# Two window attentions of a four-layer network: turned products of P and V, and new orders of the engines

## The edit

In the first attention, keys and values of a tile go into a ring of four slots. One VectorE operation per head adds the mask to the scores, writes them to SBUF and takes their extreme (the sign of q is turned, so it is a minimum). P is divided by its sums before it is turned, V is now the stationary operand, and its product with P comes out turned, two heads in the two column halves of the array; the turn of the output is gone. The tile loop is written out, and the engines go through rounds that hold work of up to three tiles.

In the deep attention, P is divided by its sums on VectorE, turned by TensorE, and copied by ScalarE (before: VectorE's block turn). V goes into a layout by windows through ten copies of a tile by DMA (before: two), and the products come out turned, four quarters of the array at a time, with 64 keys in one pass. The sum of the two parts of q moves from VectorE to GpSimd. The floor of the squared norm is now the maximum over a pair whose second element is constant. Rounds hold work of tiles k-1 to k+2.

```diff
+            def sims(n, r):
+                if not a_inside(n):
+                    return
+                if r == 0:
+                    pe.wait_ge(a_q, n + 1)
+                    pe.wait_ge(a_k, n + 1)
+                if r == 1:
+                    pe.wait_ge(a_v, n + 1)
+                if r >= 2:
+                    pe.wait_ge(a_max, 4 * n + r - 1)
+                lo = score_banks(r)
+                first, second = a_slots(n)
+                for c in range(2):
+                    for e in range(2):
+                        rows_ = slice(64 * e, 64 * e + 64)
+                        ins = nc.tensor.matmul(ps[:, lo + e, 256 * c:256 * c + 256], A_q[rows_, 2 * r + c, :],
+                                               A_k[rows_, 2 * r + c, first:second + 1:second - first, :], start=True, stop=True)
+                ins.then_inc(a_sim, 1)
+            def turn_p(n, r):
+                if not a_inside(n):
+                    return
+                pe.wait_ge(a_scaled, 4 * n + r + 1)
+                if n or r:
+                    pe.wait_ge(a_pT, 4 * n + r)
+                for j in range(4):
+                    for s in range(2):
+                        ins = nc.tensor.transpose(banks(0, 2)[:, (2 * j + s) * P:(2 * j + s + 1) * P],
+                                                  A_p[:, r % 2, j, s * P:(s + 1) * P], ident[:, :])
+                ins.then_inc(a_pT_ps, 1)
+            def pv(n, r):
+                if not a_inside(n):
+                    return
+                pe.wait_ge(a_pT, 4 * n + r + 1)
+                if r == 0:
+                    pe.wait_ge(a_v, n + 1)
+                    if n + 1 < T:
+                        pe.wait_ge(a_k, n + 2)
+                    if n:
+                        pe.wait_ge(a_z, n)
+                slots = a_slots(n)
+                for c in range(2):
+                    for s in range(2):
+                        for e in range(2):
+                            h = 4 * r + 2 * c + e
+                            ins = nc.tensor.matmul(banks(2, 2)[64 * e:64 * e + 64, (2 * r + c) * P:(2 * r + c + 1) * P],
+                                                   A_v[:, slots[s], DH * h:DH * h + DH], A_pTb[:, r % 2, 2 * e + c, s, :],
+                                                   start=(s == 0), stop=(s == 1))
+                ins.then_inc(a_pv, 1)
...
+            def step(k):
+                sims(k, 0)
+                turn_p(k - 1, 3)
+                sims(k, 1)
+                pv(k - 1, 2)
+                sims(k, 2)
+                pv(k - 1, 3)
+                sims(k, 3)
+                turn_p(k, 0)
+                project_out(k - 1)
+                turn_p(k, 1)
+                keys(k + 1)
+                queries(k + 1)
+                vals(k + 1)
+                pv(k, 0)
+                turn_p(k, 2)
+                pv(k, 1)
...
+            def probabilities(n, r):
+                if not a_inside(n):
+                    return
+                act.wait_ge(a_max, 4 * n + r + 1)
+                for j in range(4):
+                    at = 4 * r + j
+                    ins = nc.scalar.activation(A_p[:, r % 2, j, :], A_p[:, r % 2, j, :], ACT.Exp,
+                                               bias=A_nmx[:, at:at + 1], scale=-1.0, accum_out=A_rs[:, at:at + 1])
+                ins.then_inc(a_p, 1)
...
+            def step(k):
+                keep_turned(k - 1, 3)
+                probabilities(k, 0)
+                probabilities(k, 1)
+                keep_out(k - 1)
+                probabilities(k, 2)
+                keep_keys(k + 1)
+                probabilities(k, 3)
+                keep_queries(k + 1)
+                keep_values(k + 1)
...
+                lo = score_banks(r)
+                mask = mask_odd[:, :] if n % RING else mask_even[:, n % TB // 2, :]
+                for j in range(4):
+                    at = 4 * r + j
+                    ins = nc.vector.tensor_tensor_reduce(A_p[:, r % 2, j, :], mask, ps[:, lo + j // 2, 256 * (j % 2):256 * (j % 2) + 256],
+                                                         1.0, 3.0e38, ALU.add, ALU.min, A_nmx[:, at:at + 1])
+                ins.then_inc(a_max, 1)
+            def normalise(n, r):
+                if not a_inside(n):
+                    return
+                dve.wait_ge(a_p, 4 * n + r + 1)
+                nc.vector.reciprocal(A_rden[:, 4 * r:4 * r + 4], A_rs[:, 4 * r:4 * r + 4]).then_inc(a_rden, 1)
+                dve.wait_ge(a_rden, 4 * n + r + 1)
+                nc.vector.tensor_tensor(A_p[:, r % 2], A_p[:, r % 2], A_rden[:, 4 * r:4 * r + 4, None].to_broadcast([P, 4, 256]),
+                                        ALU.mult).then_inc(a_scaled, 1)
...
+            def step(k):
+                masked_min(k, 0)
+                masked_min(k, 1)
+                normalise(k, 0)
+                normalise(k, 1)
+                evac(k, 0)
+                residual(k - 1)
+                masked_min(k, 2)
+                masked_min(k, 3)
+                evac(k, 1)
+                normalise(k, 2)
+                normalise(k, 3)
+                evac(k, 2)
...
+        def rounds(step):
+            for k in range(-2, T + 1):
+                step(k)
...
+                    for g in range(2):
+                        load(D_vw[64 * g + WIN:64 * g + 64, u, 0, :], D_v[0:WIN, u, g, :], d_vw[u])
+                        for w in range(1, NQ):
+                            load(D_vw[64 * g:64 * g + 64, u, w, :], D_v[WIN * (w - 1):WIN * (w + 1), u, g, :], d_vw[u])
...
+                def step(k):
+                    next_window(k)
+                    windows(k + 1)
...
+                def add_queries(n):
+                    if not inside(n):
+                        return
+                    pool.wait_ge(d_rot_q, T * l + n + 1)
+                    nc.gpsimd.tensor_tensor(out=D_qk[:, 0, :], in0=D_t1[:, 0, :], in1=D_t2[:, 0, :], op=ALU.add).then_inc(d_q, 1)
...
+                def step(k):
+                    add_keys(k + 1)
+                    add_queries(k + 1)
+                    copy_out(k - 1)
+                    norm_queries(k + 1)
+                    norm_keys(k + 2)
...
+                def turn_p(n, e):
+                    if not inside(n):
+                        return
+                    pe.wait_ge(d_scaled, 2 * (T * l + n) + e + 1)
+                    for j in range(PAIRS // 2):
+                        at = 512 * e + P * j
+                        ins = nc.tensor.transpose(ps[:, 6 + e, P * j:P * j + P], D_p[:, at:at + P], ident[:, :])
+                    ins.then_inc(d_pT_ps, 1)
+                def values(n):
+                    if not inside(n):
+                        return
                     m = T * l + n
-                    if part == 0:
-                        pe.wait_ge(d_pT, 2 * m + e + 1)
-                        if e == 0:
-                            pe.wait_ge(d_vb, 32 * (m + 1))
-                        apart(pe)
-                    for c in range(PAIRS // 2 * part, PAIRS // 2 * part + PAIRS // 2):
-                        h = 2 * c + e
+                    pe.wait_ge(d_pT, 2 * m + 2)
+                    pe.wait_ge(d_vw[n % 2], 64 * T * l + 128 * (n // 2 + 1))
+                    if n:
+                        pe.wait_ge(d_vnext[(n - 1) % 2], 16 * T * l + 32 * ((n - 1) // 2 + 1))
+                        pe.wait_ge(d_xT, m)
+                    if n + 1 < T:
+                        pe.wait_ge(d_v, m + 2)
+                    apart(pe)
+                    for j in range(PAIRS // 2):
                         for w in range(NQ):
-                            at = slice(WIN * w, WIN * w + WIN)
-                            for k, v in enumerate((D_vb, D_v)):
-                                ins = nc.tensor.matmul(ps[at, 6 + e, DH * c:DH * c + DH], D_pT[at, e, c, k, :],
-                                                       v[at, u, DH * h:DH * h + DH], start=(k == 0), stop=(k == 1))
-                    if part:
-                        ins.then_inc(d_pv, 1)
-                def turn_out(n):
-                    pe.wait_ge(d_o, T * l + n + 1)
-                    for c in range(PAIRS):
-                        ins = nc.tensor.transpose(banks(4, 2)[:, c * P:(c + 1) * P], D_o[:, c * P:(c + 1) * P], ident[:, :])
+                            for e in range(2):
+                                for g in range(2):
+                                    key = slice(64 * g, 64 * g + 64)
+                                    d = (2 * j + e) * DH
+                                    ins = nc.tensor.matmul(ps[64 * e:64 * e + 64, 4 + g, P * j + WIN * w:P * j + WIN * w + WIN],
+                                                           D_vw[key, n % 2, w, d:d + DH], D_pT[key, e, j, WIN * w:WIN * w + WIN],
+                                                           start=True, stop=True)
                     ins.then_inc(d_oT_ps, 1)
...
+                def step(k):
+                    scores(k, 0)
```

(207 more changed lines are left out.)

390 lines of the change are left out of this document (163 added, 227 removed).

## The computation

```python
x = norm(x + attention0(x))    # layer norm, 16 heads of 64; windows of 128 keys, each with the one before
x = norm(x + ffn0(x))
x = norm(x + topk_attention(x))
x = norm(x + deep(x))          # 6 times an attention with windows of 32, and a gated FFN

# attention0, by window:  mask = (q < k) | (q > k + 128) | (k < 0)
sim  = (q * 64 ** -0.5) @ [k_prev, k_cur].T
attn = softmax(where(mask, -max, sim)); out = (attn @ [v_prev, v_cur]) @ w_out

# deep, attention of a layer: tokens shifted by one in half of the channels, then
q, k, v = split(x @ Wqkv)
q, k = rope(l2norm(q) * q_scale), rope(l2norm(k) * k_scale)
attn = softmax(where(mask, -max, 8 * q @ [k_prev, k_cur].T))    # windows of 32
x = (attn @ [v_prev, v_cur]) @ Wo + x
```

## The kernel as it stood

| what | value |
|---|---|
| time, median of 3 runs | 6181.21 us (6179.16 to 6193.03) |
| the profiled execution: its time, its span | 6177.86 us, 6176.1 us |
| granted TensorE clock, mean | 0.93 |
| busy: TensorE, VectorE, ScalarE, GpSimd | 5245.8, 3873.2, 3212.9, 1801.5 us |
| chain that ended last: VectorE, TensorE, issue, ScalarE | 32%, 24%, 14%, 13% |
| L335, first attention, P by V, 300 to 800 us | 1216 passes, 64 a tile: 19 tiles, so 26.3 us a tile |
| L1248, deep, row maximum of a half, 1400 to 1900 us | 46 operations, 2 a tile: 23 tiles, so 21.7 us a tile |
| L969, deep, P by V | 49152 passes, 256 a tile in 6 x 32 tiles |
| L1128, deep, exponentials | 1202.6 us for 3072 of 64 columns, 16 a tile |

### One profiled run, no edit

The page is one execution under the profiler, slowest core; times in us unless marked ns, Lnnn a source line. Parts: engine busy times, 40 slices in busy tenths (PEclk is TensorE's granted clock), DMA queues, the critical chain, the costliest instruction groups (busy, mean ns, idle before and its releaser), DMA issues.

```text
span 6176.1 us, 216239 instructions
## 1 busy us (share of the span) xinstructions
PE 5245.8 (85%) x94075; PEld 3810.3 (62%) x94075; DVE 3873.2 (63%) x6314; ACT 3212.9 (52%) x9540; POOL 1801.5 (29%) x1025
## 2 busy tenths in 40 slices
PE   6999987768888888888888887888888888888886
PEld 5777774446666566665666665666656666566664
DVE  3444446567676577775777756777657676576775
ACT  3444433345555455554655545555555555455552
POOL 0000000033333333332333323333233333333332
PEclk9999998989999999999999999999999999999998
DMA  1000000010000000000000001000000001000001
GB/s 44 0 0 0 0 14 0 0 32 27 27 27 27 29 27 27 27 27 26 27 27 27 26 26 30 27 27 27 30 23 27 27 27 37 16 27 27 27 27 45
DMA packets 69375, 144.78 MB, mean 23 GB/s; under 512 B 16604, under 2 KB 40864, under 8 KB 67360
## 3 DMA queue, kind: packets, MB, share of 16 engines
q1 hardware_dynamic: 68512, 131.95, 7.3%
HBM read 27.06 MB, written 4.19 MB: 5 GB/s over the span
## 4 chain that ended last, share of the span: by engine, by line
DVE 32%; PE 24%; issue 14%; ACT 13%; POOL 0%; ACTq 0%; DVEq 0%; DMA 0%; POOLq 0%; SPq 0%
ACT arena L1128 9%; PE ps L936 8%; DVE arena L1218 7%; DVE arena L1213 7%; DVE arena L1211 4%; DVE arena L1212 4%; PE ps L951 3%; ACT arena L1106 3%; PE ps L977 3%; DVE arena L1241 3%; DVE arena L1248 2%; PE ps L1088 2%; PE ps L1073 2%; PE ps L1074 2%; ACT arena L1118 1%
## 5 line engine op out<-in xcount | busy, mean ns | idle before, releaser
L1128 ACT ACTIVATE arena<-ps,arena 128x64 f32<-128x64 f32 x3072 | 1202.6, 433 | 264.1 <-DVE arena L1252 264.1
L929 PE MATMUL ps<-Wqkv,XS 128*128 128x512 f32 x2304 | 1207.5, 635 | 25.3 <-DVEq L136 22.5
L936 PE MATMUL ps<-ident,arena 128*128 128x128 f32 x3072 | 576.0, 357 | 509.3 <-DVE arena L1241 504.7
L969 PEld LDWEIGHTS ps<-arena 32*32 32x32 f32 x49152 | 766.1, 105 | 349.6 <-issue 347.5
L969 PE MATMUL ps<-arena 32*32 32x64 f32 x49152 | 860.0, 217 | 69.7 <-DVE arena L1258 34.9
L1248 DVE TENSOR_REDUCE arena<-ps 128x8 f32<-128x512 f32 x384 | 265.6, 692 | 977.8 <-PE ps L951 977.8
L936 PEld LDWEIGHTS ps<-ident,arena 128*128 128x128 f32 x3072 | 484.8, 185 | 570.7 <-DVE arena L1241 539.5
L865 POOL COPY X<-arena 128x128 f32<-128x128 f32 x192 | 55.6, 290 | 2537.8 <-DVE arena L1278 2537.8
L1128 ACT ACTIVATION_READ_ACCUMULATOR arena<-ps,arena 128x1 f32 x3072 | 716.7, 233 | 0.0
L1116 ACT COPY arena<-ps 128x1024 f32<-128x1024 f32 x192 | 194.6, 1013 | 976.4 <-PE ps L936 976.4
L855 POOL TENSOR_TENSOR arena<-arena,half 128x16 f32<-128x16 f32 x192 | 556.8, 2900 | 157.8 <-DVE arena L1222 157.8
(11 more groups left out here) (184 smaller groups left out, 8096.6 us busy)
## 6 DMA issues: line engine op xcount, KB each, us to landing
arena<-arena SPq DMA_DIRECT2D x192, 384.0 KB, 3.5
arena<-arena SPq DMA_DIRECT2D x192, 128.0 KB, 3.4
Wqkv<-in_L_ffn_Wqkv SPq DMA_DIRECT2D x7, 1536.0 KB, 6.5
Wo<-in_L_ffn_Wo SPq DMA_DIRECT2D x7, 512.0 KB, 6.9
X<-in_L_attn_x SPq DMA_DIRECT2D x4, 512.0 KB, 6.2
out_x<-X SPq DMA_DIRECT2D x8, 256.0 KB, 2.3
out_x<-arena SPq DMA_DIRECT2D x8, 256.0 KB, 2.3
W<-in_L_ffn_W SPq DMA_DIRECT2D x6, 341.0 KB
```

The source lines that it names most:

```text
L929: ins = nc.tensor.matmul(ps[:, 2 * j + c, :], XS[:, n * P:n * P + P], Wqkv[:, at], start=True, stop=True)
L936: ins = nc.tensor.transpose(banks(2 * j, 2)[:, c * P:(c + 1) * P], D_qk[:, j, c * P:(c + 1) * P], ident[:, :])
L969: ins = nc.tensor.matmul(ps[at, 6 + e, DH * c:DH * c + DH], D_pT[at, e, c, k, :], v[at, u, DH * h:DH * h + DH], start=(k == 0), stop=(k == 1))
L1128: ins = nc.scalar.activation(D_p[:, 64 * at:64 * at + 64], ps[:, 6 + e, 64 * c:64 * c + 64], ACT.Exp, bias=D_bias[:, at:at + 1], scale=D_r ...
```

## Timing with the edit

Change in run time: -21.0%.

The kernel took 4887.88 us (median of 4 runs, 4884.68 to 4900.16) against 6186.59 us before (4 runs): 0.7905 of the time, with a 95% interval of 0.7886 to 0.7923.

A forecast was written before the change was run, and what follows sets the result against it. TensorE was taken to bound the first attention; in the deep one, no engine was full and each tile's chain ran through all. 6181 - 140 (first attention) - 795 (deep attention) = about 5250 us, between 5060 and 5520.

The forecast's parts named there:

- forecast 22 us a tile and 140 us: First attention: a tile falls from 26.3 to 22 us, saving 32 x 4.3 = 140 us.
- VectorE would wait on ScalarE and hold TensorE up: First attention: VectorE, with masked minima and normalising, rises to about 17 us and waits on ScalarE; tile taken as 22.
- The term of TensorE, 19 to 22 us: First attention: TensorE's work a tile falls to 19 to 22 us through fewer mask pairs, no output turns, paired products.
- a forecast of 0.9 to 1.7: First attention: each group of sixteen P and V passes takes 0.9 to 1.7 us, against some 1.75 before.
- forecast 17.3 us a tile: Deep attention: a tile falls from 21.7 to 17.3 us with hand-overs, saving 6 x 32 x 4.4 = 845 us.
- the chain of one tile would be spread over rounds: Deep attention: new orders spread a tile's chain over three rounds, so the fullest engine and remaining waits set the tile.
- the engines' work: Deep attention, busy time a tile: TensorE about 15 us, ScalarE 15, VectorE 13.
- the 2.3 us of hand-overs: Deep attention: remaining waits between engines, on top of about 15 us of fullest engine, make the tile 17.3 us.
- the base: Deep attention: the tile time before the change, taken as 21.7 us, from which the saving was counted.
- The 50 us for filling the longer pipeline: Deep attention: filling the longer pipeline in six layers takes some 50 us off the 845 us saved.
- The way to slower: Deep attention: VectorE's normalising and scaling stand behind GpSimd's additions; 24 us a tile, about 6480 us; slower 0.05.

## Review

### Why the prediction was right in direction and too small in size

**Main cause of the outcome.** The deep attention gave most of the gain: its tile fell from 21.9 to 16.05 us, because the new order lets TensorE and ScalarE work on different tiles at the same time, and the new products leave TensorE less to do (15.3 us a tile, against 19.0 before at a clock of 0.93). Of the 1299 us (1278 between the two profiled executions), 223 come from the first attention, where TensorE was the limit before and after and simply has less to do; 1064 come from the deep part, and 9 were lost between and behind. In the deep part neither the new order nor the smaller work would have brought this alone. With an order of one tile a round put back there and the new products kept, the kernel took 6071 us (6187 with the sum of q left on GpSimd), 1183 us more than the changed kernel. With the new order kept and the value passes doubled to the 256 a tile of before, it took 5771 us with the passes in one burst and 5679 in four groups, 883 and 791 us more. The doubled passes stand in for the old products, whose other parts (the turn of the output, VectorE's block turn) weren't put back.

**The first attention, forecast 22 us a tile and 140 us.** It took 19.3 us, 223 us in all. The step that failed was that VectorE would wait on ScalarE and hold TensorE up: TensorE was busy for 100.00 of 100 us. VectorE had 15.0 us a tile (77.79% of 19.3) and not 17, and the rounds hid its waits. The term of TensorE, 19 to 22 us, held at its lower end: sixteen passes of P and V take 1.03 us in a forecast of 0.9 to 1.7. Row by row, the 7.1 us a tile come to 6.8: four mask pairs of 0.53 us and eight turns of 0.92 make 3.0, four groups of passes at 1.03 instead of 1.74 us make 2.8, and TensorE's idle time of before (18 of 500 us) makes 0.95. Of these only the pairing of the passes was tried by itself: with the column halves not alternating, sixteen passes took 1.51 us and the stage 61 us more.

**The deep attention, forecast 17.3 us a tile.** It took 16.05 over whole layers, 16.1 in the stretch looked at. That the chain of one tile would be spread over rounds was right, and the engines' work was forecast well (TensorE 15 and measured 15.3, ScalarE 15 and 14.0, VectorE 13 and 12.0). The term that was mis-sized is the 2.3 us of hand-overs on top of the fullest engine: they came to 0.8 us (16.1 - 15.3). What sets a quiet tile is a ring of 15.33 us, in which TensorE works 7.9 us and then ScalarE 7.4; the rest of TensorE's work fits into ScalarE's part. The ring leaves TensorE 0.2 us of waiting a tile, so ring and fullest engine nearly coincide, and neither has room: one more ScalarE copy of 1.01 us made the ring 0.83 us longer and the kernel 118 us slower. Of the 0.8 us, that wait is 0.2 and TensorE's pauses for instructions are 0.3 (9.3 us in 28 tiles). A smaller error lay in the base: 21.7 us a tile was counted as 23 tiles in 500 us, and the steps over whole layers were 21.9.

**The 50 us for filling the longer pipeline** came out as some 75. 192 tiles at 5.9 us less would give 1131 us, and all that follows the first attention shrank by 1055. Three things make up the difference: the way from the last tile of a layer to the first of the next grew from 128 to 134 us (32 us in five of them), a layer of 32 tiles has only 31 steps from tile to tile (35 us), and 9 us lie outside the deep part.

Put together, the forecast missed 83 us in the first attention (223 against 140) and 260 behind it (1055 against 795).

**What the forecast left out: the clock and the instruction stream.** The deep attention ran at a granted clock of 0.93 before and at 1.00 after; one tile a round with the new products, and the sum of q on VectorE, had 0.89. The clock was not put into the sum, and it came back as the waits went; by these figures that is an estimated 1.5 us a tile at most (0.07 of 21.7). And short passes cost more than their own time when many stand together: doubling 128 of them in one burst cost 4.6 us a tile, of which 2.07 are the passes.

**The way to slower** (VectorE standing behind GpSimd's additions, 24 us a tile) didn't come about in the new order: the floor of the norm takes 0.19 us, and VectorE's wait for a sum of GpSimd is 0.6 us a tile, off the ring. In the order of one tile a round GpSimd did stand in the chain: with the sum of q there the kernel took 6187 us, and 6071 with it on VectorE.

### What to carry to other kernels

Reorder and lighten together, and look for the ring: when every engine works in a fixed order over several tiles, follow the chain until it meets the same operation of the next tile; its length bounds the time of a tile from below, as the fullest engine's work does. Here the two were 0.2 us apart, so an addition to either cost time. An operation moved ahead of a hand-over to another engine joins the ring though its engine does no more work in all, as the turns of keys and of P did that were put between the value passes. Count short TensorE passes by their number in one burst too.

### What the runs showed of the hardware

TensorE ran dry of instructions in bursts of short passes, at 16 ns a pass with its weight load (2.06 us for 128). With the value passes of the deep attention doubled, an unbroken group is 128 passes with 128 weight loads, 256 instructions, with 1.26 us of pause ahead of it and 1.68 us behind; in 450 us TensorE lost 41.0 us so, against 9.3 us in the changed kernel. With the same passes broken up by slower ones it lost 6.9 us. In the three traces all 44 pauses over 0.7 us between such passes ended 1.2 to 1.6 us after a 16 KB packet of the instruction queue had landed. The Trainium skill (Runtime: NRT & Kernel Launch, Instruction fetch mechanics) says that an engine's instructions are refilled in blocks of 256. The distance between the pauses agrees. It also says that the fetch is hidden, as instructions go out more slowly than they come in; here the measurement differs and decides.

Behind two such pauses in one tile, with TensorE busy for 3.06 of 6 us, the granted clock fell from 0.91 to 0.55 for the next 6.5 us, in which eight turns took 1.97 us instead of 1.09 and sixteen passes of the output projection 3.27 instead of 1.95. The work behind the pauses was dearer, although TensorE was then busy without a gap. Not every tile had this: over 450 us the mean was 0.95.
